# A ring of eight gathered token tiles, later weight loads, interleaved routing, and bias-table operations beside the last scatters

**Trace summary.** The page is one execution under the profiler, slowest core; times in us unless marked ns, Lnnn a source line. Parts: engine busy times, 40 slices in busy tenths (PEclk is TensorE's granted clock), DMA queues, the critical chain, the costliest instruction groups (busy, mean ns, idle before and its releaser), DMA issues.

```text
span 693.9 us, 11405 instructions
## 1 busy us (share of the span) xinstructions
PE 575.4 (83%) x4069; PEld 464.0 (67%) x4075; DVE 441.6 (64%) x954; ACT 251.8 (36%) x738; POOL 308.2 (44%) x385
## 2 busy tenths in 40 slices
PE   1899888965998819999589999999999888887282
PEld 0787777754995615665577898888887666665271
DVE  5999999956766401222487676776563588884635
ACT  2323232232334202332033532444254376766020
POOL 0245566654440655663177657665774112121101
PEclk9999999987999957999899999999999999999677
DMA  7200000630014181232100000000000000000001
GB/s 255 59 16 17 17 15 17 229 138 1 17 38 158 47 317 61 92 85 78 37 17 0 17 16 31 1 1 2 1 1 8 1 17 10 17 1 2 0 1 61
DMA packets 14951, 32.92 MB, mean 47 GB/s; under 512 B 2512, under 2 KB 11504, under 8 KB 14000
## 3 DMA queue, kind: packets, MB, share of 16 engines
q1 hardware_dynamic: 12544, 25.64, 10.9%
q0 software_dynamic: 2208, 6.03, 2.8%
q10 hardware_dynamic: 144, 0.52, 0.3%
HBM read 27.05 MB, written 5.14 MB: 46 GB/s over the span
## 4 chain that ended last, share of the span: by engine, by line
PE 40%; issue 30%; POOL 9%; DVE 8%; POOLq 7%; ACT 3%; DMA 2%; DVEq 2%; SPq 0%; ACTq 0%
PE PS L1945 7%; PE PS L1903 6%; PE PS L1673 4%; PE PS L1813 4%; PE PS L1919 3%; POOL WK L291 3%; PE PS L1632 2%; PE PS L1834 2%; POOLq L632 2%; POOL X L527 2%; PE PS L1832 2%; POOLq L567 1%; PE PS L1929 1%; POOL shift L549 1%; ACT WK L1486 1%
## 5 line engine op out<-in xcount | busy, mean ns | idle before, releaser
L1304 ACT ACTIVATE WK<-PS 128x256 f32<-128x256 f32 (+4 forms) x160 | 65.3, 447 | 93.4 <-PE PS L1834 18.7
L1903 PE MATMUL PS<-XT,big 128*128 128x128 f32 x512 | 64.8, 281 | 4.5 <-DVE WK L1131 4.0
L1903 PEld LDWEIGHTS PS<-XT,big 128*128 128x128 f32 x512 | 60.6, 195 | 11.5 <-DVE WK L1158 6.2
L1486 ACT ACTIVATE WK<-PS,nmx 128x64 f32<-128x64 f32 (+1 forms) x128 | 41.5, 353 | 64.4 <-DVE nmx L1166 64.4
L1632 PE MATMUL PS<-WK,const 128*128 128x256 f32 x256 | 60.7, 398 | 3.1 <-DVE WK L821 3.1
L1632 PEld LDWEIGHTS PS<-WK,const 128*128 128x128 f32 x256 | 51.5, 202 | 12.7 <-issue 4.9
L1945 PE MATMUL PS<-big,WK 128*128 128x256 f32 x256 | 56.7, 380 | 0.7 <-ACT WK L1304 0.7
L1945 PEld LDWEIGHTS PS<-big,WK 128*128 128x128 f32 x256 | 48.1, 190 | 7.6 <-ACT WK L1304 1.5
L1015 DVE TENSOR_TENSOR WK<-WK,PS 128x176 f32<-128x176 f32 x23 | 7.8, 338 | 66.5 <-ACT WK L1435 66.5
L667 POOL TENSOR_TENSOR WK<-WK 128x512 f32<-128x512 f32 x32 | 40.9, 1278 | 20.6 <-DVE WK L1158 20.6
L523 POOL TENSOR_TENSOR ve<-mv,const 128x1 f32<-128x1 f32 x16 | 3.2, 200 | 104.1 <-DVE mv L719 104.1
(11 more groups left out here) (300 smaller groups left out, 1347.0 us busy)
## 6 DMA issues: line engine op xcount, KB each, us to landing
gu_w<-in_gu_w SPq DMA_DIRECT2D x1, 3528.0 KB, 11.3
WK<-taps_dram SPq DMA_DIRECT2D x16, 128.0 KB, 2.9
WK<-in_expert_down_w SPq DMA_DIRECT2D x1, 2048.0 KB, 7.6
big<-in_wq SPq DMA_DIRECT2D x1, 2048.0 KB, 7.6
big<-in_wo SPq DMA_DIRECT2D x1, 2048.0 KB, 7.8
signs<-back_dram SPq DMA_DIRECT2D x8, 256.0 KB, 2.7
down<-in_ctxE SPq DMA_DIRECT2D x1, 1536.0 KB, 12.1
x_dram<-X SPq DMA_DIRECT2D x8, 128.0 KB, 1.7
```

The costliest lines, as they stand in the source:

```text
L1304: return act.activation(dst, src, ACT.Copy)
L1486: last = act.activation(weights(i)[:, n * w:(n + 1) * w], PS[:, k, n * w:(n + 1) * w], ACT.Exp, bias=nmx[:, b % 2, h:h + 1], scale=D1 ** - ...
L1903: last = pe.matmul(item_ps(2 + i)[:, n * T:(n + 1) * T], wq[:, k, c:c + D1], XT[:, b % 2, k, :], start=(k == 0), stop=(k == KC - 1))
```

**Old kernel.**

- median of 3 runs: 693.07 us (690.43 to 693.65)
- the profiled execution: 695.7 us, span 693.9 us
- TensorE matmul busy: 575.4 us, 83% of the span
- VectorE busy: 441.6 us, 64%
- GpSimd busy: 308.2 us, 44%
- ScalarE busy: 251.8 us, 36%
- mean granted TensorE clock: 0.942

**Task.**

```python
def _L0_ffn_ref(hidden_states, gate_weight, gate_up_weights, down_weights, shared_gate_up, shared_down):
    ...
    scores = jax.nn.softmax(logits, axis=-1)
    topk_w, topk_idx = jax.lax.top_k(scores, TOP_K)            # TOP_K = 2 of E = 8
    combine = jnp.zeros((T, E), x.dtype).at[jnp.arange(T)[:, None], topk_idx].add(topk_w)
    gu = jnp.einsum('th,efh->tef', x, gate_up_weights)
    act = jax.nn.silu(gu[..., :F]) * gu[..., F:]               # F = 176
    y = jnp.einsum('tef,te,ehf->th', act, combine, down_weights)
    sgu = x @ shared_gate_up.T                                 # Fs = 352
    sact = jax.nn.silu(sgu[:, :Fs]) * sgu[:, Fs:]
    y = y + sact @ shared_down.T
...
def _L1_attn_ref(x, Wq, bq, Wk, bk, Wv, bv, Wo, bo):
    ...
    q = apply_rope((x @ Wq + bq) ...)                          # the bias is rotated with q
```

**Modification.** The ring of gathered tiles has eight places instead of four and lies in `w0`, the place of the last stage's `w2`. The loads of the second layer's other weights are issued later: `wo` once twelve tiles are transposed, and `xwq`, `xwkv`, `w1`, `w2` and the small ones after the loads that bring rows back. The six operations of the bias table no longer follow the first gathers; one stands in each of six turns at the end of the loop, ahead of a scatter. The making of the one-hot rows is a function of its own and comes after `add_shared(0)` and `shared_product(2)` on VectorE, and TensorE's shared-expert work is ordered otherwise around `rank()` and `invert()`.

```diff
--- before.py
+++ after.py
@@ -43,7 +43,7 @@
 FSH = 352
 NF = NE * FE + FSH
 NT = 23
-NB = 4
+NB = 8
 NS = 5
 H1, D1 = 16, 128
 H2, D2 = 32, 8
@@ -340,8 +340,8 @@
         s_silu = late3[:, 0:2 * FSH].rearrange("p (b n) -> p b n", b=2)
         s_act = late3[:, 2 * FSH:4 * FSH].rearrange("p (b n) -> p b n", b=2)
         s_aT = late3[:, 4 * FSH:4 * FSH + 6 * P].rearrange("p (b n) -> p b n", b=2)
-        t_x = late3[:, 2176:2176 + NB * C].rearrange("p (b n) -> p b n", b=NB)
-        t_xT = late3[:, 3200:3200 + 3 * C].rearrange("p (b k t) -> p b k t", b=3, k=KC)
+        t_x = w0[:, 0:NB * C].rearrange("p (b n) -> p b n", b=NB)
+        t_xT = late3[:, 2176:2176 + 3 * C].rearrange("p (b k t) -> p b k t", b=3, k=KC)
         xT_half = WK[3][:, :, 512:512 + 4 * C].rearrange("p u (b k t) -> p u b k t", b=4, k=KC)
         t_silu = WK[2][:, 0, 0:2 * FE].rearrange("p (b n) -> p b n", b=2)
         t_act = WK[2][:, 0, 2 * FE:4 * FE].rearrange("p (b n) -> p b n", b=2)
@@ -485,13 +485,8 @@
                 store_x(b)
             for dst, src, loaded in ((wq, a["wq"], w3_in), (wkv, a["wkv"], w3_in), (bv, rows("bv", D1), w3_in), (bo, rows("bo", C), w3_in)):
                 sp.dma_start(dst, src).then_inc(loaded, 16)
-            sp.wait_ge(S["C_tx"], 4)
-            for dst, src, loaded in ((wo, a["wo"], w3_in), (xwq, a["xwq"], w4_in), (xwkv, a["xwkv"], w4_in),
-                                     (b1, a["b1"], w5_in), (b2, rows("b2", C), w5_in),
-                                     (wr, rows("wr", C), w5_in), (br, rows("br", 1), w5_in)):
-                sp.dma_start(dst, src).then_inc(loaded, 16)
-            sp.dma_start(w1, a["w1"]).then_inc(w5_in, 16)
-            sp.dma_start(w2, a["w2"]).then_inc(w5_in, 16)
+            sp.wait_ge(S["C_tx"], 12)
+            sp.dma_start(wo, a["wo"]).then_inc(w3_in, 16)
 
             def load_back(b):
                 if b == 0:
@@ -504,6 +499,10 @@
 
             for b in range(B):
                 load_back(b)
+            for dst, src, loaded in ((xwq, a["xwq"], w4_in), (xwkv, a["xwkv"], w4_in), (w1, a["w1"], w5_in), (w2, a["w2"], w5_in),
+                                     (b1, a["b1"], w5_in), (b2, rows("b2", C), w5_in),
+                                     (wr, rows("wr", C), w5_in), (br, rows("br", 1), w5_in)):
+                sp.dma_start(dst, src).then_inc(loaded, 16)
             sp.wait_ge(normed, 2 + B)
             for b in range(B):
                 if b >= 2:
@@ -627,14 +626,16 @@
             for i in range(NB):
                 gather_rows(i)
             pool.wait_ge(w7_in, 32)
-            for n in range(6):
-                rotate_bias(n // 3, n % 3)
-                pool.drain()
             for i in range(NT + 3):
                 if i + NB < NT:
                     gather_rows(i + NB)
+                if 0 <= i + NB - NT < 6:
+                    rotate_bias((i + NB - NT) // 3, (i + NB - NT) % 3)
+                if i + NB - NT in (1, 2, 4):
+                    pool.drain()
                 if i >= 3:
                     scatter_rows(i - 3)
+            pool.drain()
 
             def experts_rstd(b):
                 p = b % 2
@@ -963,6 +964,9 @@
                 dve.tensor_scalar(route["tile"], route["raised"], -ROUND, None, ALU.add)
                 dve.drain()
                 dve.scalar_tensor_tensor(route["row"], route["tile"], -float(P), route["slots"], ALU.mult, ALU.add)
+
+            def one_hot():
+
                 dve.tensor_tensor(tile_hot, cst("iota", NT).unsqueeze(1).broadcast_to([P, 2 * B, NT]),
                                   route["tile"].unsqueeze(2).broadcast_to([P, 2 * B, NT]), ALU.is_equal)
                 dve.drain()
@@ -1054,6 +1058,7 @@
             place()
             add_shared(0)
             shared_product(2)
+            one_hot()
             choose_experts()
             invert()
             for b in range(1, NS):
@@ -1779,17 +1784,19 @@
             route_logits(B - 1)
             shared_gates(1)
             shared_transpose(0)
+            shared_gates(2)
             rank()
-            shared_gates(2)
             shared_down(0)
             shared_transpose(1)
             shared_gates(3)
+            shared_transpose(2)
+            shared_down(1)
             invert()
-            shared_down(1)
-            for b in range(2, NS):
+            shared_gates(4)
+            shared_down(2)
+            for b in (NS - 2, NS - 1):
                 shared_transpose(b)
-                if b + 2 < NS:
-                    shared_gates(b + 2)
+            for b in (NS - 2, NS - 1):
                 shared_down(b)
 
             pe.wait_ge(w6_in, 16)
```

**Effect.** The edit saved 2.9% of the run time.

| | before | changed |
|---|---|---|
| median of 4 runs | 693.36 us (690.43 to 696.16) | 674.5 us (671.64 to 676.01) |
| the profiled execution | 695.7 us, span 693.9 us | 671.64 us, span 669.8 us |
| mean granted TensorE clock | 0.942 | 0.96 |

The ratio is 0.9713, 95% interval 0.9669 to 0.9757: the change takes away 18.9 us of the medians. A fourth run of the kernel before moves its median from 693.07 to 693.36 us. The two spans differ by more, 24.1 us, but 3.6 us of that lies ahead of the change: the ranking matmul stands at 218.53 us before and at 214.98 us in the changed kernel. Those stages are the same program, but the granted clock in them was lower before: 0.97 against 1.00 from 60 to 120 us, and 0.93 against 0.95 from 120 to 215 us. So the traces are compared from the first gather on.

The account below looks back on a forecast made before the run. The prediction took TensorE to bound the routed-expert stage once it runs, starved before that by the late fifth gather. 14.4 + 5.9 + 1.5 - 0.5 = 21.3 us off 693.07 us gave 671.8 us, range 667 to 680.

Parts of the forecast that it names:

- The wait and the clock, 14.4 + 5.9 us: TensorE at the fifth gather: the whole 14.4 us wait goes, and the slow 12 us at clock 0.51 shrink by 5.9 us.
- The loads beside the gather: Weights loaded beside the fifth gather go elsewhere, one of 2 MB beside later gathers; no size of its own in the sum.
- The deep ring as cover: Ring of eight puts four more gathers ahead of the six bias operations and covers the late loads; no separate size.
- The late bias operations, 0.5 us: End of tile loop: bias operation plus scatter slightly exceed a tile's time, GpSimd catches up within five tiles; 0.5 us charged.
- the sum of 21.3 us: Whole change: 14.4 + 5.9 + 1.5 - 0.5 us taken off the kernel's time.
- The new order of routing and shared expert, 1.5 us: Before the first gather: interleaving fills the ranking matmul's 2.6 us wait, of which 1.5 us is counted as gain.
- The way to no gain: Tile loop: late load and bias operations delay scatters, TensorE stalls at lower clock, costing some 25 us; slower given 0.03.

**Why the prediction was right, and where single steps were not.**

**The main cause.** The kernel became 18.9 us faster (693.36 to 674.5 us) mainly because GpSimd no longer computes six bias operations between the fourth and the fifth gather. Before, TensorE waited 14.4 us for that gather and then worked 12 us at a granted clock of 0.51. Moving these operations with their drains and nothing else, with the old ring, loads and order, gave 679.7 us, some 14 of the 18.9 us. Its tile loop, from the first tile's gate matmul to the end of the last tile's product, fell from 86.0 to 66.2 us. The other way round, with everything changed but the six operations and their drains put back in one row behind the first eight gathers, the kernel took 686.3 us. So ring, loads and order together gave 7 to 8 us without the move, and 5.2 us on top of it. GpSimd has one stream of work for gathers, scatters and arithmetic; the Trainium skill, page "TensorE: Matmul & The Clock Gate", section "Architectural detail: the array is 16× 32×32, not 1× 128×128", says that each core of GpSimd works strictly first in, first out. The traces agree: with the six behind eight gathers the ninth gather went out at 255.2 us, 0.8 us after the last of the six had ended and 15.5 us after the eighth.

**The wait and the clock, 14.4 + 5.9 us: right.** The prediction took the whole wait and half of the slow 12 us. Without the six operations in the changed kernel its loop takes 65.8 us, that is 20.2 us shorter than before, against the 20.3 us counted. The slow stretch was at TensorE's lower clock level, 1.2 GHz instead of 2.4 GHz, after 14.4 us without work; with no such wait the clock stayed at 1.00 through the loop. The Trainium skill, page "TensorE: Matmul & The Clock Gate", section "What's actually happening", calls the throttled state the default, released by activity; the trace agrees, as the clock was 0.51 behind the wait of 14.4 us and 0.50 behind waits of 9.8 and 5.1 us in two other kernels, and came back to 1.00 in each while TensorE worked.

**The loads beside the gather: rightly no term of their own.** The fifth gather landed 7.0 us after its issue, beside some 5 MB of weight loads. With only those loads moved it landed in 3.5 us, TensorE still waited 9.8 us, and the kernel took 691.1 us, a ratio of 0.9951 to before. The loads had made up 3.5 us of the wait of 14.4 us, which the prediction counted whole.

**The deep ring as cover: not what it is for.** The prediction let the ring of eight put gathers ahead and cover the late loads. With a ring of four and the early loads the loop had no wait for a gather at all. What the deeper ring gives is that the last gather is issued four turns of GpSimd's loop earlier, so that the bias operations can stand in turns 15 to 20 instead of 19 to 24. Put back to turns 19 to 24, with all else changed, they took the kernel to 679.1 us, against 679.7 us with the ring of four: the last scatter went out 10.2 us after TensorE's last product, and VectorE waited 6.9 us for the rows to come back. Four turns are worth 4.6 us of the medians. A ring of four with the operations in turns 15 to 20 was not tried.

**The late bias operations, 0.5 us: too small.** The prediction said that GpSimd would catch up within the last five tiles. It did not quite: the last scatter started 1.9 us after TensorE's last product, and ScalarE, waiting for output places, held TensorE for 1.3 us in the last tiles. The loop is 2.1 us longer than without the six operations. The 1.9 us themselves cost nothing, as two batches of the shared expert still keep TensorE busy then; with the old order the same lateness left a tail of 11.65 us (the tail is the time from TensorE's last product of the tiles to the first transpose of the next layer). But in the profiled execution the clock fell after the 1.3 us wait, and the shared expert's gate matmuls took 6.69 us, against 5.00 us behind the same wait in the kernel with the old order, whose clock stayed at 1.00. So this part seems to belong to the execution and not to the change. Loop and tail together are 3.8 us of the trace. The medians with and without the six, 674.5 and 673.3 us, are closer than that, and their intervals overlap.

**A gain that the prediction did not have.** The tail fell from 15.08 to 11.64 us where nothing slowed it. Before, GpSimd stood still for 3.6 us between the two operations of the first batch's norm factor, on the path to the next layer. The waits of GpSimd in the kernel before, 330 to 342 us, show it:

```profile
POOL ve_c L642 <- DVE mv_c L1042: 10.9, 2, 8.5
POOL rstd_c L644 <- issue: 3.6, 1, 3.6
```

The wait of TensorE ahead of the next layer's first transpose in the same kernel:

```profile
PE PS L1864 <- DVE X L1047: 5.9, 1, 5.9
```

In the changed kernel these two operations are 0.15 us apart, as its timeline of GpSimd shows:

```profile
314.12 0.57 POOL L645 TENSOR_TENSOR rstd_c<-ve_c,const 128x1 f32<-128x1 f32 x1 [0.15 <-issue]
```

That is 3.4 us less, and TensorE's wait there is 2.5 instead of 5.9 us, again 3.4 us less. With the bias operations behind eight gathers and no drain in or behind the loop, a gap of 3.3 us stood at the norm factor again, and the tail was 14.8 us. In the changed kernel a gap of 3.7 us stands in turn 16 of GpSimd's loop instead, behind the first drain there, where GpSimd has some slack. The gain of 3.4 us about paid for what the bias operations cost in their new place. So it is in part luck that the sum of 21.3 us came near the measured 18.9: its last term was too small, its term for the new order was not found, and this gain was missing.

**The new order of routing and shared expert, 1.5 us: not seen in the traces, not settled by the medians.** The prediction let it fill most of the 2.6 us for which the ranking matmul waited. That wait did fall to 0.3 us, but the ranking matmul still waits for VectorE, and the first gather comes 12.2 us behind it in both kernels, when VectorE's chain has ended. TensorE, ahead of its work, then waited 1.7 us for the one-hot rows, and in three of four traces with the new order the clock fell to about 0.6 for the next 4 us. With the old order it fell behind the wait of 2.6 us in two of four. From the ranking to the first tile the profiled kernels took 19.3 us before and 19.1 changed. The changed kernel with the old order took 675.9 us against 674.5, with intervals that overlap.

**The way to no gain** (stalls on the ring of three outputs and the lower clock for most of the loop, 697 us) did not come about: the steady 53 us of the loop had TensorE busy throughout, at 1.00.

**What to carry to other kernels.**

When one engine issues transfers for others, look for arithmetic in its stream ahead of a transfer that someone will wait for. Moving six operations of 2 us, with their drains, out of that place was worth 14 us, and their new place matters too: late enough to be behind the last gather, early enough that the scatters catch up before something waits for all of them. A deeper buffer may be worth its memory for the slot that it opens in the schedule, even where the shallow one already fed the consumer. Here that is argued, as the shallow ring was not run with the earlier slot; test it by moving the work and the buffer separately. And check where a short idle piece moves to when work is reordered around it, as the clock may fall behind the new one just as behind the old.

**What the runs showed of the hardware.**

**The first drain of GpSimd behind a row of indirect transfers has a cost that grows with their number.** A drain, `pool.drain()`, stands in the program between an operation and a later one that reads its result. The gap at that drain, with the transfers issued since the one before counted from the program's order:

| kernel, place of the drain | transfers | gap, us |
|---|---|---|
| before, behind the first bias operation | 4 | 0.49 |
| changed, bias operations behind eight gathers | 8 | 0.81 |
| the same, at the norm factor | 38 | 3.27 |
| before, at the norm factor | 42 | 3.59 |
| changed, in turn 16 | 36 | 3.73 |
| bias operations in turns 19 to 24, in turn 20 (both kernels) | 40 | 4.05 |

The first four rows lie within 0.06 us of 0.17 + 0.08 us for each transfer (0.49, 0.81, 3.21 and 3.53). The last two, where a scatter follows the drain instead of an operation, are 0.7 us above that line and again 0.08 us a transfer apart. In the same three kernels the later drains, with one and two transfers since the drain before, are followed by gaps of only 0.85 and 0.93 us. Two of these rows, both timelines of GpSimd, the first from the kernel with the bias operations behind eight gathers and the second from the kernel before:

```profile
243.43 1.91 POOL L609 TENSOR_TENSOR big<-const,big 128x1024 f32<-128x1024 f32 x1 [0.81 <-issue]
```

```profile
337.72 0.57 POOL L644 TENSOR_TENSOR rstd_c<-ve_c,const 128x1 f32<-128x1 f32 x1 [3.59 <-issue]
```

In the changed kernel and in both with the bias operations in turns 19 to 24, no data moved on any queue during the gap, so it is not a transfer in flight that the drain waits for. The Trainium skill, page "DMA: Bandwidth & Descriptors", section "SWDGE vs HWDGE vs iDMA", says that GpSimd's own cores compute the descriptors of its transfers in software. That some bookkeeping of these is settled at the drain is an argument, and no run here shows it; no run had the drain alone changed either. A drain behind the last transfer, where GpSimd waits for another engine anyway, hides the cost.
